# Flamingo-style gated attention and mixture of experts: another order of the attention part, and low halves of shared weights and rows by GpSimd

## The chip, the cores and the metric

One Trainium2 chip, one of its cores. The time is the device time of one launch in microseconds (us). Engines: TensorE (PE), VectorE (DVE), ScalarE (ACT), GpSimd (POOL), and SyncE (SP), which only issues DMAs.

## The reference

Input x is 4 x 256 rows of 256 values. `_layernorm` is over the last axis.

```
def _L0_xattn_ref(p, k_v, W_k, b_k, ln_gamma, ln_beta):
    kv = k_v @ W_k.T + b_k
    out = jnp.einsum('bij,bjd->bid', p, kv)
    sim = jnp.einsum('bid,bjd->bij', out, kv) * 256 ** (-0.5)
    sim = (sim - mean(sim)) * rsqrt(var(sim) + 1e-6) * ln_gamma + ln_beta
    return softmax(sim)

x = x + tanh(g_xattn[0]) * _L0_xattn_ref(_layernorm(x), ctx_512, W_k, b_k, ln_gamma, ln_beta)
x = x + tanh(g_ffn[0]) * moe(_layernorm(x))

def moe(x):                      # 8 experts, each row goes to its best 2
    logits = x @ router_w
    top_logits, top_indices = top_k(logits, 2)
    scores = softmax(top_logits)
    combined = sum over both of scores * (silu(x @ w1[e] left half) * (x @ w1[e] right half) @ w2[e])
    shared = silu(x @ w_gate) * (x @ w_up) @ w_down
    return combined + shared
```

## The kernel before

The 1024 rows lie as 8 tiles of 128 rows. They are worked in two halves of four tiles (`HT` = 4, `hf` = 0 and 1), so that the second half's attention runs beside the first half's shared experts. There is no scheduler: each engine has one program, written out by hand, and semaphores tie them together. Each engine works its list strictly in that order, so the order of the lines is the order of the work.

Precision. Products that matter are made from float16 halves: a float32 tensor w is scaled by a power of two, its high half is the float16 of it (ACT), its low half the float16 of what is left (DVE, one instruction with two inputs that computes raw * scale - high). A matrix product is then high*high + high*low + low*high, three float16 matmuls in one PSUM bank. For the shared weights `w_gate` and `w_up` (m = 0, 1) these are `wsh` and `wsl`, for the normed rows, transposed, `hTh` and `hTl`, and for the rows that are written to DRAM and gathered later by expert, `h_parts`.

Attention of a half: PE makes kv and the similarities (`values`, `keys`, `ctx_rows`, `similarity`), DVE takes their statistics (`sim_stats`, line 545), a reciprocal square root in 11 dependent steps (`rsqrt`, lines 454 to 463), scales (`scored`, line 548) and takes the maximum (`largest`, line 552), ACT takes the exponential (line 955), DVE divides (`weights`, lines 565 and 566) and adds to x (`attended`, line 569), takes statistics of the sum (`stats_of`, line 574), a second `rsqrt`, and norms the rows (`normed`, line 637). PE transposes them (`trans_h`, line 1149); ACT makes the high half (`hT_high`, line 970), DVE the low half (`hT_low`, line 631).

Shared experts: a list of 24 slots, `SLOTS`: for each half eight "up" slots (c = 0 to 7, twelve matmuls each of 512 columns, lines 1235 to 1237) and four "down" slots (line 1251). After a slot the lists `steps_before` and `steps_after` of DVE and ACT say what else is done there. An up slot ends in a silu by ACT (line 1025) and a product by DVE (`shared_product`, line 651), and the product frees the pair of PSUM banks. By `turn`, slot c = 3 of the first half takes the banks of c = 0. The weights' low halves are made by DVE in four column groups (`shared_low`, line 591, two instructions each): group 0 and 1 around `hT_low(0)`, group 2 after `softmax_in(HT, NT)`, group 3 after slot 4. The scale of m comes from a sum of squares (`shared_square`, line 911), a matmul with ones (`norm_shared`, line 1123), and three small DVE instructions (lines 503, 508, 509); the high halves are line 918 (`shared_high`), in two column halves for each m.

Between these, PE runs matmuls of zeros whose result nobody reads (`warm_up`, line 1069), 13, 10, 12 and 8 of them before the first up slot.

After slot 8 DVE works the routing (top two, prefix sums, table), after slot 22 the 23 blocks of 128 gathered rows begin: `up_side` (line 1180), `trans_a` (line 1188), `down` (lines 1198 and 1201). GpSimd makes constants at the start and then waits until about 95 us, where it issues the gathers of rows (line 401) and the additions to the output (line 426).

Of the kernel before, what the change touches and what calls it, by code (L numbers as in the profile page):

```python
# [5 lines left out]
def gated_attention_moe(nc, x, xT, ctx_w, bk, small, w1, w2, wg, wu, wd, out):  # L6
# [9 lines left out]
    P = 128  # L16
# [18 lines left out]

    FIXED = 3
# [17 lines left out]
    with ctx:  # L54
# [3 lines left out]
        def sem(name):  # L58
# [179 lines left out]
        sqs_ready, norms_done, scales_ready, highs_ready, lows_ready = (  # L238
            sem(n) for n in ("sqs_ready", "norms_done", "scales_ready", "highs_ready", "lows_ready"))
# [3 lines left out]
        h_high_ready, h_low_ready = sem("h_high_ready"), sem("h_low_ready")  # L243
# [160 lines left out]


# [24 lines left out]
        def _(dve):  # L430
# [109 lines left out]
            x_variance(0, HT)  # L540

# [8 lines left out]
            def largest(t):  # L550
                dve.wait_ge(z_ready, t + 1)
                dve.tensor_tensor_reduce(out=z_sb[:, t, :], in0=z_sb[:, t, :], in1=bet_sb, scale=1.0, scalar=3.0e38,
                                         op0=ALU.add, op1=ALU.min, accum_out=nmax[:, t:t + 1]).then_inc(max_ready, 1)

# [30 lines left out]
            def shared_low(g):  # L585

                cols = slice(g * GW, (g + 1) * GW)
                for m in range(2):
                    dve.wait_ge(highs_ready, g // 2 * 2 + m + 1)
# [4 lines left out]
            dve.wait_ge(gate_in, 16)  # L594
            link(dve.tensor_scalar(bet_sb, bet_sb, -1.0, None, ALU.mult))
# [20 lines left out]
            for t in range(HT):  # L616
                stats_of(t)
            settle()
            shared_scale(1)()
# [22 lines left out]
            shared_low(1)  # L642
            softmax_in(HT, NT)
            shared_low(2)
# [123 lines left out]
            def h_low(hf):  # L768
                tiles = slice(hf * HT, (hf + 1) * HT)
                dve.wait_ge(h_high_ready, hf + 1)  # L770
                dve.scalar_tensor_tensor(h_parts[:, tiles, 1, :], h_sb[:, tiles, :], H_SCALE, h_parts[:, tiles, 0, :],
                                         ALU.mult, ALU.subtract).then_inc(h_low_ready, 1)

# [577 lines left out]
```

## Time and profile before

| | us |
|---|---|
| Median of 3 runs | 223.57 |
| Lowest and highest | 223.05, 226.22 |
| The profiled execution's own time | 222.81 |
| Its span, first to last instruction | 221.0 |
| Mean granted TensorE clock, share of full | 0.987 |

In the profile a name like `wsl<-w1l,wscale_s,wsh` is output<-inputs, and L591 is line 591. The raw shared weights lie in `w1l` until they are used up, `mid` holds the similarities, `xT_sb` holds the normed rows (`h_sb`), `early` the products of the shared experts, and `w2l` the `h_parts`. A float32 matmul shows as two records for each instruction. "idle before <-X" is what ended an engine's idle time, and times with a start count from the start of the span.

### The profile page before, as it was taken

The numbers are of one execution on the slowest core, as the hardware profiler recorded it, in microseconds if no ns is written. First come the engines' busy times: TensorE is split into PE (matmuls) and PEld (weight loads), VectorE is DVE, ScalarE is ACT, GpSimd is POOL, SyncE is SP. The second block draws the span as 40 slices with busy tenths as digits, with TensorE's granted clock in tenths as the row PEclk, the third lists the DMA queues.
The fourth block names the chain that finished last, engine by engine and source line by source line (L and its number), as shares of the span: only waits on it lengthen the run. The fifth ranks groups of instructions, "written<-read, shape, count | busy, mean of one in ns | idle before, by whom it ended". The sixth has DMA issues, their size and how long they took to land.

```text
span 221.0 us, 4145 instructions
## 1 busy us (share of the span) xinstructions
PE 204.7 (93%) x1156; PEld 127.4 (58%) x1156; DVE 158.1 (72%) x471; ACT 129.7 (59%) x216; POOL 66.6 (30%) x69
## 2 busy tenths in 40 slices
PE   7998579999999989999999999999999999999960
PEld 2564233364798634557776676556656766665640
DVE  2679899997589899699338778878786764444440
ACT  2237929637896084629197888788875344344420
POOL 6000000000000000056102366737086858535432
PEclk9999699999999999999999999999999999999998
DMA  6999900000221620249825888979748586554233
GB/s 175 309 429 423 373 7 0 0 1 3 95 96 28 259 95 0 46 191 217 264 93 154 262 164 247 183 156 266 100 80 119 92 129 89 90 98 49 24 33 43
DMA packets 21896, 30.32 MB, mean 137 GB/s; under 512 B 13778, under 2 KB 17234, under 8 KB 20466
## 3 DMA queue, kind: packets, MB, share of 16 engines
q1 hardware_dynamic: 17312, 23.75, 34.3%
q0 software_dynamic: 4416, 6.03, 19.6%
q10 hardware_dynamic: 146, 0.27, 0.5%
q8 instruction: 11, 0.18, 0.3%
q14 instruction: 11, 0.09, 0.2%
HBM read 21.39 MB, written 5.64 MB: 122 GB/s over the span
## 4 chain that ended last, share of the span: by engine, by line
PE 69%; DVE 23%; ACT 2%; issue 2%; POOLq 1%; DVEq 0%
PE bank L1180 26%; PE bank L1198 8%; PE bank L1251 7%; PE bank L1201 4%; PE bank L1188 4%; PE bank L1235 4%; PE bank L1237 4%; PE bank L1236 4%; PE bank L1069 3%; DVE wsl L591 2%; DVE w1l L492 2%; DVE early L651 2%; PE bank L1138 2%; DVE mid L548 1%; DVE w2l L497 1%
## 5 line engine op out<-in xcount | busy, mean ns | idle before, releaser
L401 POOL DMA_INDIRECT mid<-h_rows,rows x23 | 25.7, 1116 | 111.1 <-DVE rows L766 91.2
L1180 PE MATMUL bank<-w1h,mid 128*128 x184 | 59.0, 379 | 0.0
L426 POOL DMA_INDIRECT out_rows<-early,rows x23 | 37.2, 1617 | 38.4 <-DMA out_rows<-early,rows 29.4
L1180 PE MATMUL bank<-w1l,mid 128*128 x92 | 34.9, 379 | 0.0
L815 DVE SCALAR_TENSOR_TENSOR xT_sb<-bank,act_e,sg 128x512 f32<-128x512 f32 x23 | 17.3, 750 | 20.7 <-PE bank L1180 20.7
L1251 PE MATMUL bank<-wd_sb,early 128*128 128x256 f32 x128 | 29.0, 382 | 0.4 <-DVE early L651 0.4
L1180 PEld LDWEIGHTS bank<-w1h,mid 128*128 128x128 f16 x184 | 18.4, 100 | 18.5
L1251 PEld LDWEIGHTS bank<-wd_sb,early 128*128 128x128 f32 x128 | 24.0, 190 | 4.6 <-DVE early L651 1.3
L997 ACT ACTIVATE sg<-bank,silu_e 128x512 f32<-128x512 f32 x23 | 15.8, 687 | 18.0 <-PE bank L1180 18.0
L1235 PE MATMUL bank<-hTh,wsh 128*128 128x512 f16 x64 | 24.3, 379 | 1.9 <-DVE x_sb L833 0.8
L1237 PE MATMUL bank<-hTh,wsl 128*128 128x512 f16 x64 | 24.2, 379 | 0.0
L1236 PE MATMUL bank<-hTl,wsh 128*128 128x512 f16 x64 | 24.2, 379 | 0.0
L1040 ACT ACTIVATE early<-bank,y_f 128x256 f32<-128x256 f32 x23 | 10.8, 468 | 20.4 <-PE bank L1201 19.2
L1198 PE MATMUL bank<-w2h,early 128*128 x88 | 20.5, 273 | 0.2 <-DVE early L845 0.2
L1198 PE MATMUL bank<-w2l,early 128*128 x88 | 20.5, 273 | 0.0
L492 DVE SCALAR_TENSOR_TENSOR w1l<-stage,wscale,w1h 128x1024 f16<-128x1024 f32 x16 | 20.3, 1276 | 0.0
L901 ACT ACTIVATE w1h<-stage,wscale 128x1024 f16<-128x1024 f32 x16 | 17.4, 1138 | 2.1 <-DVE wscale L472 2.1
L845 DVE SCALAR_TENSOR_TENSOR early<-early,bank 128x512 f16<-128x512 f16 x22 | 15.1, 685 | 3.7 <-ACT early L1032 3.4
L891 ACT ACTIVATE w1h<-stage 128x1024 f16<-128x1024 f32 x16 | 16.7, 1045 | 0.0
L855 DVE SCALAR_TENSOR_TENSOR early<-bank,y_f,early 128x256 f32<-128x256 f32 x23 | 11.0, 479 | 7.1 <-ACT early L1040 7.1
L1069 PE MATMUL bank<-warm 128*128 128x512 bf16 x43 | 14.0, 492 | 1.3 <-DVE warm L512 1.3
L1032 ACT ACTIVATE early<-bank 128x512 f16<-128x512 f32 x22 | 13.1, 597 | 3.0 <-issue 2.0
(212 smaller groups left out, 323.3 us busy)
## 6 DMA issues: line engine op xcount, KB each, us to landing
stage<-in_w SPq DMA_DIRECT2D x8, 1024.0 KB, 5.2
stage<-in_w SPq DMA_DIRECT2D x8, 512.0 KB, 5.6
xT_sb<-in_xT SPq DMA_DIRECT2D x2, 512.0 KB, 6.9
x_sb<-in_x SPq DMA_DIRECT2D x2, 512.0 KB, 8.2
w1l<-in_wg SPq DMA_DIRECT2D x1, 1024.0 KB, 10.8
w1l<-in_wu SPq DMA_DIRECT2D x1, 1024.0 KB, 12.6
wd_sb<-in_wd SPq DMA_DIRECT2D x1, 1024.0 KB, 19.4
h_rows<-w2l SPq DMA_DIRECT2D x2, 512.0 KB, 2.6
```

The source lines that it names most:

```text
L401: pool.indirect_dma_start(out=xg[b % NX], out_offset=None, in_=h_dram, in_offset=bass.IndirectOffsetOnAxis(ap=rows[:, b:b + 1], axis=0)).t ...
L426: pool.indirect_dma_start(out=out, out_offset=bass.IndirectOffsetOnAxis(ap=rows[:, b:b + 1], axis=0), in_=ysb[b % 3], in_offset=None, comp ...
L492: dve.scalar_tensor_tensor(w1l[:, e, k, :], stage[:, e % 2, k * F2:(k + 1) * F2], wscale[:, e, 0:1], w1h[:, e, k, :], ALU.mult, ALU.subtra ...
L815: dve.scalar_tensor_tensor(act[:, :], bank[2][:, :], act_e[:, bass.ds(e, 1)], sg, ALU.mult, ALU.mult).then_inc(act_ready, 1)
L901: se.activation(w1h[:, e, k, :], stage[:, e % 2, k * F2:(k + 1) * F2], ACT.Copy, scale=wscale[:, e, 0:1]).then_inc(high1_ready, 1)
L1069: pe.matmul(bank[b][:, :], warm[:, 0:P], warm[:, :], start=True, stop=True)
L1180: last = pe.matmul(bank[(0, 2)[side]][:, :], x_[s][:, k * P:(k + 1) * P], w_[:, bass.ds(e, 1), k, side * F:(side + 1) * F].rearrange("p a ...
L1198: pe.matmul(y[:, 0:D], aTh[:, c * P:(c + 1) * P], w_[:, bass.ds(e, 1), c, :].rearrange("p a d -> p (a d)"), start=(c == 0 and w_ is w2h), ...
L1235: pe.matmul(b[:, :], wh_, hTh[:, k, cols], start=(k == 0), stop=False)
L1236: pe.matmul(b[:, :], wh_, hTl[:, k, cols], start=False, stop=False)
L1237: last = pe.matmul(b[:, :], wl_, hTh[:, k, cols], start=False, stop=(k == KC - 1))
L1251: last = pe.matmul(bank[Y_BANK[n_down % 3]][:, 0:D], saT[:, m, c * P:(c + 1) * P], wd_sb[:, m, :], start=(m == 0), stop=(m == SC - 1))
```

## The change

Lines of the diff that only name semaphores are left out.

1. GpSimd makes the low halves of column groups 1, 2 and 3 of both shared weights (`shared_low_here`), each with two instructions: raw * scale in place, then minus the high half. DVE keeps group 0. GpSimd also makes the low halves of the rows for DRAM (`h_low_here`), in the same way, in place of DVE's `h_low`.
2. DVE: the first half's softmax takes the first maximum before the second score; its division comes in two pairs of tiles; the small steps of the weights' scales move into the pauses of `rsqrt` and of `weights`; the sign change `rs` moves behind `hT_low(0)`.
3. ACT: the square sum of m = 0 comes before the second `keys`, that of m = 1 after the squares of the similarities; three of four `shared_high` come before the first transposes and the fourth after slot 1; ACT norms two of the first four tiles (`ACT_TILES` = 2).
4. PE: `similarity` of the first half before `values(1)`; 12 and 6 matmuls of zeros in place of 10, 12 and 8; the first up slot in another order (`first_up`), which starts with what needs only `hTh`.

```diff
@@ gpsimd @@
+            def shared_low_here(g, m):
+                cols = slice(g * GW, (g + 1) * GW)
+                raw = raws[:, m * NS:(m + 1) * NS].rearrange("p (k f) -> p k f", k=KC)[:, :, cols]
+                pool.wait_ge(highs_ready[m], g // 2 + 1)
+                pool.tensor_scalar(raw, raw, wscale_s[:, m:m + 1], None, ALU.mult).then_inc(scaleds_here, 1)
+                count[0] += 1
+                pool.wait_ge(scaleds_here, count[0])
+                pool.tensor_tensor(wsl[:, m, :, cols], raw, wsh[:, m, :, cols], ALU.subtract).then_inc(lows_here_ready, 1)
+
+            def h_low_here(hf):
+                tiles = slice(hf * HT, (hf + 1) * HT)
+                pool.wait_ge(h_high_ready, hf + 1)
+                pool.wait_ge(hT_done, KC * (hf + 1))
+                pool.tensor_scalar(h_sb[:, tiles, :], h_sb[:, tiles, :], H_SCALE, None, ALU.mult).then_inc(h_scaled, 1)
+                pool.wait_ge(h_scaled, hf + 1)
+                pool.tensor_tensor(h_parts[:, tiles, 1, :], h_sb[:, tiles, :], h_parts[:, tiles, 0, :], ALU.subtract).then_inc(h_low_ready, 1)
+
+            for g in range(1, GROUPS):
+                for m in range(2):
+                    shared_low_here(g, m)
+            for hf in range(2):
+                h_low_here(hf)
@@ vector @@
-            between = [x_stats(t) for t in range(HT, NT)]
-            rsqrt(rs[:, 0:HT], var[:, 0:HT], 0, HT, between, negative=True)
-            assert not between
-            softmax_in(0, HT)
+            rsqrt(rs[:, 0:HT], var[:, 0:HT], 0, HT, [x_stats(t) for t in range(HT, NT)], negative=True)
+            softmax_first()
             x_variance(HT, NT)
-            shared_exponent(0)()
-            settle()
+            weights(0, 2, [shared_exponent(0)])
             shared_scale(0)()
-            weights(0, HT)
-            for t in range(HT):
-                attended(t)()
-            shared_exponent(1)()
+            attended(0)()
+            attended(1)()
+            weights(2, HT)
+            attended(2)()
+            attended(3)()
             for t in range(HT):
                 stats_of(t)
-            settle()
-            shared_scale(1)()
             settle()
             norm_variance(0, HT)
...
-            rsqrt(rh[:, :], var[:, :], 0, NT)
+            idle = lambda: None
+            rsqrt(rh[:, :], var[:, :], 0, NT, [idle] * 3 + [shared_exponent(1), idle, shared_scale(1)])
             norm_offset(0, HT)
-            link(dve.tensor_scalar(rs[:, HT:NT], rh[:, HT:NT], -1.0, None, ALU.mult))
...
             def normed(hf):
                 dve.wait_ge(rh_ready, hf + 1)
-                for t in range(hf * HT, (hf + 1) * HT):
+                for t in range(hf * HT, hf * HT + (HT if hf else HT - ACT_TILES)):
...
             normed(0)
             shared_low(0)
             hT_low(0)
-            shared_low(1)
+            link(dve.tensor_scalar(rs[:, HT:NT], rh[:, HT:NT], -1.0, None, ALU.mult))
             softmax_in(HT, NT)
-            shared_low(2)
             weights(HT, NT)
...
             steps_before = {
-                8: [lambda: h_low(1)],
...
-                4: [lambda: shared_low(3)],
-                5: [lambda: h_low(0)],
@@ scalar @@
             values(1)
+            shared_square(0)
             keys(1)
             rows_out(1)
             se.wait_ge(gate_in, 16)
             se.activation(tanhs[:, :], gates, ACT.Tanh).then_inc(tanh_ready, 1)
-            shared_square(0)
...
             exponentials(0, HT)
-            shared_square(1)
             for t in range(HT, NT):
...
-            for m in range(2):
-                shared_high(m, 0)
+            shared_square(1)
+            shared_high(0, 0)
+            shared_high(0, 1)
+            shared_high(1, 0)
+            se.wait_ge(rh_ready, 1)
+            se.wait_ge(x1_ready, HT)
+            for t in range(HT - ACT_TILES, HT):
+                se.activation(h_sb[:, t, :], x_sb[:, t, :], ACT.Identity, scale=rh[:, t:t + 1], bias=offh[:, t:t + 1]).then_inc(h_too_ready, 1)
...
             hT_copy(0)
-            for m in range(2):
-                shared_high(m, 1)
             exponentials(HT, NT)
...
             steps_after = {
+                1: [lambda: shared_high(1, 1)],
@@ tensor @@
-            values(1)
             for t in range(HT):
                 similarity(t)
+            values(1)
...
-            warm_up(10, 7)
+            warm_up(12, 7)
             pe.wait_ge(scales_ready, 1)
             norm_shared(1)
             pe.wait_ge(exp_ready, HT)
-            warm_up(12, 7)
+            warm_up(6, 7)
             trans_h(0)
-            warm_up(8, 7)
+
+            def first_up():
+                gate, up = bank[G_BANK[0]][:, :], bank[U_BANK[0]][:, :]
+                for m, b in ((0, gate), (1, up)):
+                    for k in range(KC):
+                        pe.wait_ge(hTh_ready, k + 1)
+                        pe.wait_ge(highs_ready[m], 1)
+                        pe.matmul(b, wsh[:, m, k, 0:P], hTh[:, k, 0:512], start=(k == 0), stop=False)
+                    pe.wait_ge(lows_ready, m + 1)
+                    for k in range(KC):
+                        pe.matmul(b, wsl[:, m, k, 0:P], hTh[:, k, 0:512], start=False, stop=False)
+                for k in range(KC):
+                    pe.wait_ge(hTl_ready, k + 1)
+                    for m, b in ((0, gate), (1, up)):
+                        last = pe.matmul(b, wsh[:, m, k, 0:P], hTl[:, k, 0:512], start=False, stop=(k == KC - 1))
+                last.then_inc(sup_done, 1)
+
...
-                    if hf == 0 and c % 2 == 0:
-                        pe.wait_ge(lows_ready, 2 * (c // 2 + 1))
+                    if hf == 0 and c in (2, 4, 6):
+                        pe.wait_ge(lows_here_ready, c)
```

How the lists of the engines stand before and after, at three places. DVE before, from the first half's statistics to the second softmax (`wsl` is the low half, `r_y`, `r_p`, `r_q` are of `rsqrt`):

```order
L457 TENSOR_TENSOR r_p<-r_y 128x8
L462 SCALAR_TENSOR_TENSOR r_q<-r_p,var 128x8
L463 SCALAR_TENSOR_TENSOR rh<-r_q,r_y 128x8
L583 SCALAR_TENSOR_TENSOR offh<-rh,mvh 128x4
L626 TENSOR_SCALAR rs<-rh 128x4
L637 TENSOR_SCALAR xT_sb<-x_sb,rh,offh 128x256 x4
L591 SCALAR_TENSOR_TENSOR wsl<-w1l,wscale_s,wsh 128x2x256 x2
L631 SCALAR_TENSOR_TENSOR hTl<-bank,hTh 128x512 x2
L591 SCALAR_TENSOR_TENSOR wsl<-w1l,wscale_s,wsh 128x2x256 x2
L548 SCALAR_TENSOR_TENSOR mid<-bank,rs,params 128x256 x2
```

And DVE now, at the same place:

```order
L486 TENSOR_TENSOR r_p<-r_y 128x8
L491 SCALAR_TENSOR_TENSOR r_q<-r_p,var 128x8
L492 SCALAR_TENSOR_TENSOR rh<-r_q,r_y 128x8
L623 SCALAR_TENSOR_TENSOR offh<-rh,mvh 128x4
L671 TENSOR_SCALAR xT_sb<-x_sb,rh,offh 128x256 x2
L631 SCALAR_TENSOR_TENSOR wsl<-w1l,wscale_s,wsh 128x2x256 x2
L665 SCALAR_TENSOR_TENSOR hTl<-bank,hTh 128x512 x2
L676 TENSOR_SCALAR rs<-rh 128x4
L579 SCALAR_TENSOR_TENSOR mid<-bank,rs,params 128x256 x2
```

DVE norms two tiles in place of four, makes one pair of `wsl` there in place of two, and `rs` stands behind `hTl`.

ACT before, from the first half's exponentials (`mid`, `esum`) to the second half's:

```order
L911 ACTIVATE wsh,sumsq_s<-w1l 128x2048
L955 ACTIVATE mid,esum<-mid,nmax 128x256 x4
L911 ACTIVATE wsh,sumsq_s<-w1l 128x2048
L963 ACTIVATE mid,ssim<-bank 128x256 x4
L918 ACTIVATE wsh<-w1l,wscale_s 128x2x512 x2
L970 ACTIVATE hTh<-bank 128x512 x2
L975 ACTIVATE mid<-bank 128x512 x2
L918 ACTIVATE wsh<-w1l,wscale_s 128x2x512 x2
L955 ACTIVATE mid,esum<-mid,nmax 128x256 x4
```

ACT now:

```order
L979 ACTIVATE mid,esum<-mid,nmax 128x256 x4
L986 ACTIVATE mid,ssim<-bank 128x256 x4
L935 ACTIVATE wsh,sumsq_s<-w1l 128x2048
L942 ACTIVATE wsh<-w1l,wscale_s 128x2x512 x3
L994 ACTIVATE xT_sb<-x_sb,offh,rh 128x256 x2
L999 ACTIVATE hTh<-bank 128x512 x2
L1004 ACTIVATE mid<-bank 128x512 x2
L979 ACTIVATE mid,esum<-mid,nmax 128x256 x4
```

The third high half (of three) and the two normed tiles stand ahead of `hTh`, and the squares of the similarities ahead of the square sum.

GpSimd now, behind its constants (before, the first gather of rows followed at once; the pair of L416 and L419 comes six times, that of L425 and L427 twice):

```order
L401 AFFINE_SELECT before<-before 128x128
L416 TENSOR_SCALAR w1l<-w1l,wscale_s 128x2x256
L419 TENSOR_TENSOR wsl<-w1l,wsh 128x2x256
L416 TENSOR_SCALAR w1l<-w1l,wscale_s 128x2x256
L419 TENSOR_TENSOR wsl<-w1l,wsh 128x2x256
```

```order
L425 TENSOR_SCALAR xT_sb<-xT_sb 128x1024
L427 TENSOR_TENSOR w2l<-xT_sb,w2l 128x4x256
L425 TENSOR_SCALAR xT_sb<-xT_sb 128x1024
L427 TENSOR_TENSOR w2l<-xT_sb,w2l 128x4x256
L405 DMA mid<-h_rows,rows 128x512 x7
```

All sixteen stand ahead of the gathers in GpSimd's list.

## Rows read from the trace of the kernel before

**Rows 1.** The page, parts 1 and 4: busy time, and the chain by engine.

```profile
PE 204.7 (93%) x1156; PEld 127.4 (58%) x1156; DVE 158.1 (72%) x471; ACT 129.7 (59%) x216; POOL 66.6 (30%) x69
...
PE 69%; DVE 23%; ACT 2%; issue 2%; POOLq 1%; DVEq 0%
```

**Rows 2.** The chain of waits from 22 to 43 us: start us, length us, what.

```profile
22.59 1.90 ACT wsh L911 x2
...
25.23 0.16 DVE nexp_s L503
25.39 1.32 DVE stats L574 x4
...
26.73 0.15 DVE wscale_s L508
...
27.67 0.18 DVE r_y L454
...
30.16 1.38 DVE xT_sb L637 x4
31.54 1.32 DVE wsl L591 x2
32.86 1.20 DVE hTl L631 x2
...
38.33 1.33 DVE wsl L591 x2
...
40.04 1.67 DVE x_sb L569 x4
41.71 0.67 DVE early L651
...
42.43 0.39 PE bank L1235
```

**Rows 3.** The chain later: routing and the first block.

```profile
63.99 0.24 DVE logit L657
...
77.78 0.49 DVE x_sb L833
...
108.88 2.61 PE bank L1180 x12
```

**Rows 4.** Timeline, TensorE and ACT: start us, length us, engine, line, operation [idle before].

```profile
19.65 2.32 PE L1069 MATMUL bank<-warm 128*128 128x512 bf16 x10
...
25.05 4.06 PE L1069 MATMUL bank<-warm 128*128 128x512 bf16 x12
...
25.82 2.25 ACT L918 ACTIVATE wsh<-w1l,wscale_s 128x1024 f16<-128x1024 f32 x2
...
30.63 1.41 PE L1149 MATMUL bank<-ident,xT_sb 128*128 128x128 f32 x8 [1.52 <-DVE xT_sb L637]
...
34.21 0.38 PE L1235 MATMUL bank<-hTh,wsh 128*128 128x512 f16 x1 [0.45 <-DVE hTl L631]
```

**Rows 5.** TensorE in windows: busy us (count), granted clock, DMA share, GB/s.

```profile
24.20:24.40 0.20, 0.00 (x0) 0.78 0.97 410
...
27.60:27.80 0.20, 0.20 (x2) 0.69 0.36 123
```

**Rows 6.** Timeline, ACT from 38 us.

```profile
38.52 0.49 ACT L955 ACTIVATE mid<-mid,nmax 128x256 f32<-128x256 f32 x1
...
39.13 1.28 ACT L1025 ACT_TABLE_LOAD   x1
...
40.42 0.69 ACT L1025 ACTIVATE sg<-bank,up_f 128x512 f32<-128x512 f32 x1
```

**Rows 7.** Timeline, TensorE at the sixth up slot.

```profile
52.46 0.38 PE L1235 MATMUL bank<-hTh,wsh 128*128 128x512 f16 x1 [0.39 <-DVE wsl L591]
```

**Rows 8.** GpSimd's groups at the start: busy us, mean ns.

```profile
L376 POOL MEMSET early<- 1x1024 f32 x1 | 0.9, 944 | 0.0
L397 POOL TENSOR_SCALAR_AFFINE_SELECT before<-before 128x128 bf16<-128x128 bf16 x1 | 0.3, 299 | 0.0
```

More of the change, by code:

```diff
@@ L33, in gated_attention_moe @@
     NB = (TOPK * T + E * (P - 1)) // P
+    ACT_TILES = 2
     FIXED = 3
@@ L237, in gated_attention_moe @@
         order_ready = sem("order_ready")
-        sqs_ready, norms_done, scales_ready, highs_ready, lows_ready = (
-            sem(n) for n in ("sqs_ready", "norms_done", "scales_ready", "highs_ready", "lows_ready"))
+        sqs_ready, norms_done, scales_ready, lows_ready = (
+            sem(n) for n in ("sqs_ready", "norms_done", "scales_ready", "lows_ready"))
+        highs_ready = [sem(f"highs_ready{m}") for m in range(2)]
+        scaleds_here, lows_here_ready = sem("scaleds_here"), sem("lows_here_ready")
+        h_scaled = sem("h_scaled")
         hTh_ready, hTl_ready = sem("hTh_ready"), sem("hTl_ready")
@@ L403, in gather @@
                                         ).then_inc(xg_in[b % NX], 16)
+            count = [0]
+            def shared_low_here(g, m):
[18 more added lines that the diff above has]
+                h_low_here(hf)
             pool.wait_ge(h_out, 64)
@@ L540, in _ @@
             x_variance(0, HT)
+            dve.wait_ge(gate_in, 16)
+            link(dve.tensor_scalar(bet_sb, bet_sb, -1.0, None, ALU.mult))
             def sim_stats(t):
@@ L553, in largest, with softmax_first @@
                                          op0=ALU.add, op1=ALU.min, accum_out=nmax[:, t:t + 1]).then_inc(max_ready, 1)
+            def softmax_first():
+                for t in range(HT):
+                    scored(t)
+                    if t == 0:
+                        largest(0)
+                    elif t > 1:
+                        largest(t - 1)
+                largest(HT - 1)
             def softmax_in(a, b):
@@ L588, in shared_low @@
                 for m in range(2):
[L589 removed]
+                    dve.wait_ge(highs_ready[m], g // 2 + 1)
                     raw = raws[:, m * NS:(m + 1) * NS].rearrange("p (k f) -> p k f", k=KC)
@@ L766, in slot_rows @@
                 dve.tensor_scalar(rows[:, :], padrow[:, :], float(T), None, ALU.add).then_inc(rows_ready, 1)
[L768 to L772, printed above, removed]
             def second_stats():
@@ L917, in shared_high @@
                 raw = raws[:, m * NS:(m + 1) * NS].rearrange("p (k f) -> p k f", k=KC)
-                se.activation(wsh[:, m, :, cols], raw[:, :, cols], ACT.Copy, scale=wscale_s[:, m:m + 1]).then_inc(highs_ready, 1)
+                se.activation(wsh[:, m, :, cols], raw[:, :, cols], ACT.Copy, scale=wscale_s[:, m:m + 1]).then_inc(highs_ready[m], 1)
             se.dma_start(wk_sb[C:C + 1, :], bk).then_inc(bk_in, 16)
@@ L1146, in trans_h @@
                         pe.wait_ge(sact_ready, 3)
-                    pe.wait_ge(h_ready, hf * HT + t + 1)
+                    if hf == 0 and t >= HT - ACT_TILES:
+                        pe.wait_ge(h_too_ready, t - (HT - ACT_TILES) + 1)
+                    else:
+                        pe.wait_ge(h_ready, hf * (HT - ACT_TILES) + t + 1)
                     for k in range(KC):
@@ L1224, in _ @@
                         pe.wait_ge(hT_ready, KC)
-                    if hf == 0 and c % 2 == 0:
-                        pe.wait_ge(lows_ready, 2 * (c // 2 + 1))
+                    if hf == 0 and c in (2, 4, 6):
+                        pe.wait_ge(lows_here_ready, c)
                     if hf and c in (1, 2):
                         pe.wait_ge(sum_ready, HT)
-                    if n_up in (0, SC):
+                    if n_up == SC:
                         pe.wait_ge(hTl_ready, KC * (hf + 1))
                     cols = slice(hf * 512, (hf + 1) * 512)
-                    for m, b in ((0, bank[G_BANK[turn(hf, c)]]), (1, bank[U_BANK[turn(hf, c)]])):
+                    if n_up == 0:
+                        first_up()
+                    for m, b in () if n_up == 0 else ((0, bank[G_BANK[turn(hf, c)]]), (1, bank[U_BANK[turn(hf, c)]])):
                         for k in range(KC):
@@ L1237, in _ @@
                             last = pe.matmul(b[:, :], wl_, hTh[:, k, cols], start=False, stop=(k == KC - 1))
-                    last.then_inc(sup_done, 1)
+                    if n_up:
+                        last.then_inc(sup_done, 1)
                     n_up += 1
```

7 lines of the change are left out of this document (3 added, 4 removed).

## The prediction, made before the changed kernel was timed

> **What bounds the kernel now.** I read the page first: PE is busy 93% of the span and holds 69% of the chain that ended last, DVE 23% of it [rows 1]. So PE is the bound over the span, and the question is where DVE is. The chain of waits in order of time says it: from 22 to 42.4 us nearly every step is DVE's [rows 2], and PE waits for it before the first up slot (34.21 us [rows 4]) and again before slot c = 3 (42.43). Behind that PE waits for DVE twice in the shared experts: some 0.5 us at 52.46, released by `wsl` [rows 7], and some 0.9 us at 78.3, behind the routing that starts at 63.99 when PE's router is done and ends with the sum at 77.78 [rows 3]. The second wait hangs on PE's own router and moves with it. From 108.88 the blocks of rows are PE's work. So what the change can bring is how much earlier slots c = 3 and c = 6 start, since all behind them follows PE; what it does to DVE or ACT elsewhere brings nothing.
>
> **The change part by part.** Times are those of the profiled execution, with GpSimd's work costing DVE nothing and PE at its full clock; both are then put in question.
>
> *To the first norm.* Before, DVE begins `rsqrt` at 27.67 and the norm at 30.16 [rows 2]. The wait for the scale of m = 1 goes: line 503 came at 25.23, 0.42 us after DVE had ended `attended`. The scale steps behind the statistics, 26.71 to 26.95 [rows 2], go into pauses of `rsqrt` (-0.24, and I add 0.1 there). `rs` goes behind `hTl` (-0.1). The second pair of divisions adds a reciprocal, a product and their pauses (+0.45), but the first pair no longer waits for the fourth exponential (-0.35). The first maximum ahead of the second score leaves a hole on DVE (+0.1). `similarity` ahead of `values(1)` brings the statistics forward by the little that ACT's copy of oT leaves (-0.15). Sum -0.7: the norm starts at 29.5.
>
> *The first norm to the second softmax.* Two of four tiles go to ACT: -0.69, half of the 1.38 of line 637 [rows 2]. ACT is free for them: its exponentials end at 22.6, then come squares of 1.5 in all, the square sum 1.9 [rows 2] and three high halves of 1.12 each [rows 4], and the last waits for the scale of m = 1 near 28.3, so all end near 29.4. If these slip by 0.1 or 0.2 it costs the same on the third transpose. `wsl` of group 0 (1.32) stays, then `hTl` starts at 29.5 + 0.7 + 1.3 = 31.5 in place of 32.86 and ends at 32.7. ACT's `hTh` for it is ready by then, since PE transposes from 29.9 (before, eight in 1.41 with the waits for DVE's four tiles [rows 4]; 1.1 without). The next pair of `wsl` (1.32; before there were three such pairs up to 40 us, of which one stands in the rows at its place and the last at 38.33) is GpSimd's now, `rs` adds 0.2: second softmax at 32.9 in place of 35.38, -2.5.
>
> *To c = 3.* The third pair of `wsl` (1.33 at 38.33 [rows 2]) goes too, but then the last exponential is what is late: before it ran at 38.52 and ended at 39.11 [rows 6], now 2.5 earlier, so the division starts at 36.65 in place of 39.65. That is -3.0. `attended` 1.67 and the first product 0.7 follow [rows 2]: the banks are free at 39.5. PE must have done three up slots by then: it starts with `hTh` at 31.5, its twelve matmuls with pauses for `hTh`, `wsl` and `hTl` end near 34.3, and 24 more at 0.217 (2.61 for 12 [rows 3]) end at 39.5. So c = 3 starts at 39.5 in place of 42.43, -2.9, and PE has no slack there.
>
> *Behind it.* The first silu needs a table load of 1.28 and 0.69 for itself [rows 6], from 36.6: 38.6, hidden under `attended`. `shared_high(1, 1)`, 1.1 us of ACT, now stands between the silus of c = 1 and c = 2; it is hidden, as c = 5 takes the banks only at 46.4 and needs DVE's fourth product by then (45.9 by my count: 2.0 of statistics, two products of 0.7, a second `rsqrt` of 2.3, the first having taken 27.67 to 29.9). The wait at 52.46 was for a pair of `wsl` [rows 7], which DVE no longer has: -0.5. `h_low` (twice 1.2) leaves DVE in places where PE did not wait for it; nothing. Sum of all: -3.4.
>
> *GpSimd's own work.* No row shows it at this kind of work. The nearest are 0.944 us for a fill of 1024 elements and 0.299 for a masked copy of 128 [rows 8]. An operation of 512 elements is then between 0.47 and 1.2 with one input, and one with two between 0.47 and 2.4. I take 0.6 and 1.2, near the fill's rate per operand, so 1.8 for a pair, with 3.6 as the upper end. Groups 1 and the first of 2 run from about 27.2 (first high half done) to 34; the last three pairs start at about 41, when `shared_high(1, 1)` is done, and are wanted by c = 4 (one) and by c = 6 (all three) at 49 to 51: room for 2.6 to 3.3 each. So at my value they are hidden; at the upper end they come 1 to 3 us late. The two pairs for the rows (3.6 each) end some 20 us ahead of the gathers that read them.
> By the Trainium skill (GPSIMD Engine Reference, Performance versus the Vector engine) an addition of 2048 float32 takes GpSimd 4497 ns, by which 512 would be an estimate of 1.1 us; the sum would stay.
>
> *The clock.* Before, PE's warm-up ended at 21.97 [rows 4] and the granted clock fell from 2.4 to 1.2 GHz at 24.3, after 2.3 us of nothing; it came back at 27.7, some 2.6 us after the second warm-up began at 25.05 [rows 4, 5]. Now the twelve matmuls end at 23.4 and the square sum of m = 1 comes at 26.1: 2.7 us of nothing again. Then six matmuls follow, at the low level 2.6 us long, to 29.4; before there were twelve here and eight more behind the transposes. Work to the first up slot is thin: transposes, and pauses. I take it that the clock falls and is not back before PE has worked on for a similar 2.7 us in the up slots. Cost: the transposes take 2.1 in place of 1.1, which puts `hTl` 0.9 later, PE's first matmul at 32.4, and to 35.1 it does 6 matmuls at 0.43; the 30 left take 6.4 at 0.217: c = 3 at 41.5, -0.9 in place of -2.9, while DVE (40.4) is no longer the bound. With the 0.5 at c = 6: **-1.4**. If the clock holds it is -3.4; these are the ends of this term, both possible with nothing else changed.
>
> So the forecast: 222.81 - 1.4 = 221.4 for an execution like the profiled one. That one lies 0.76 under the median of the runs shown, so against the median 223.57 - 1.4 = 222.2 us.
>
> **The rivals.**
> 1. *GpSimd stops DVE.* Both read SBUF, and it may be that one with two operands there waits until the other's instruction is over. Nothing in the trace of before speaks for or against: GpSimd's reading work ends at 4.6 us, ahead of DVE's first sum. What it would do: the first pair starts at 27.2 in the middle of `rsqrt`, whose multiplications read two small tensors in SBUF. Each time one ends, GpSimd's waiting instruction goes first and DVE's next waits for its 0.6 or 1.2 us: +1.5 on the norm. The pair of `wsl` behind it meets group 1: about 1.0 and 0.6 more. The 3.0 gained at the division are used up and c = 3 starts at 42.5, +0.1. The next `rsqrt` (at 46 us) meets the last two pairs: 2.0 more, product of c = 3 at 51.0 in place of 49.3 needed, so c = 5 waits 1.7; less the 0.5 at c = 6: +1.2, 224.8 us. PE has slack here, so the low clock adds nothing. It turns to slower when GpSimd's two instructions together take over some 1.4 us; at 3.6 a pair it is about +3.
> The Trainium skill states this as a rule (SBUF — State Buffer, rules for kernel authors): with two SBUF inputs on VectorE while the GpSimd operation reads SBUF, "the second one to issue" blocks until the first is done. No row here bears on it.
> 2. *The clock holds, nobody is stopped.* For it: in 27.7 to 31.1 of before PE was also idle for 1.5 us ahead of the transposes [rows 4] and the clock stayed. -3.4, 220.2 us.
> 3. *GpSimd is late.* If a pair takes 3.6 us or more, c = 6 waits for it: about +2 on the forecast, 224 us. Against it: it needs twice my value.
> The change also does what it says in every part: nothing of the second half's attention is moved off the path but `rs` and the low halves.
>
> **How the numbers follow.** Forecast 0.40, GpSimd stops DVE 0.35, the clock holds 0.20, GpSimd late 0.05. Range: down to 219.8, under the clock's rival by the uncertainty of its small terms; up to 226.0, which takes in the first rival with GpSimd at up to 2.5 a pair; beyond lie its upper prices. Two per cent, about what a measurement of this kernel can tell from no change, is 4.5 us: faster is under 219.1, slower over 228.0. No case reaches either without its end prices: faster 0.05 (the clock's rival with a further stall gone), slower 0.03 (the first rival at GpSimd's upper end), same 0.92.
>
> **What would show it.** Right: the norm (now at lines 671 and 994) starts near 29.5, the second softmax near 33 to 34, the first up matmul near 32.4 with a granted clock of 0.5 for some of 27 to 35 us, c = 3 near 41.5, no wait at c = 6, and the first block near 107.5 in place of 108.88. Rival 1: a `rsqrt` step of DVE beginning or ending with a GpSimd instruction and lasting far over 0.17 us, norm at 31 or later. Rival 2: granted clock of 1.0 from 27 on and the first block at 105.5. Rival 3: PE waiting for GpSimd's line 419. Wrong altogether would be a wait for ACT ahead of the transposes, which now has high halves, two tiles and `hTh` in one row: each microsecond it is late there moves PE and DVE alike.

## The result, and the profile after

| | before | changed |
|---|---|---|
| Median, 20 runs each, us | 223.04 | 226.77 |
| Lowest, us | 222.0 | 225.24 |
| Ratio to before | 1 | 1.0156, 95% interval 1.013 to 1.0182 |
| Profiled execution: time, span, us | 222.81, 221.0 | 226.32, 224.6 |

The changed kernel is 1.6% slower. The medians are over all runs, the ratio over those in the chip's faster state (four of the changed kernel's 20 fell in its slower one), so the two differ slightly. The page after, parts 1 and 4, answers to [rows 1]:

```profile
PE 204.2 (91%) x1143; PEld 127.2 (57%) x1144; DVE 159.6 (71%) x463; ACT 130.6 (58%) x218; POOL 92.9 (41%) x85
...
PE 66%; DVE 24%; DMA 4%; issue 2%; ACT 1%; POOLq 1%; SPq 0%; DVEq 0%
```

GpSimd went from 66.6 to 92.9 us of busy time; DVE, which was to be relieved, went from 158.1 to 159.6. The groups of GpSimd's new work follow, in the view of groups (busy us in all, mean ns of one):

```profile
L416 POOL TENSOR_SCALAR w1l<-w1l,wscale_s 128x512 f32<-128x512 f32 x6 | 9.4, 1569 | 30.9 <-ACT wsh L942 30.9
L419 POOL TENSOR_TENSOR wsl<-w1l,wsh 128x512 f16<-128x512 f32 x6 | 7.0, 1174 | 0.5
L425 POOL TENSOR_SCALAR xT_sb<-xT_sb 128x1024 f32<-128x1024 f32 x2 | 5.6, 2786 | 5.7 <-ACT w2l L1010 5.7
L427 POOL TENSOR_TENSOR w2l<-xT_sb,w2l 128x1024 f16<-128x1024 f32 x2 | 4.3, 2132 | 0.2
```

A pair for a column group takes 1.57 + 1.17 = 2.7 us, not the 1.8 that the prediction took. The chain of waits of the changed kernel up to slot c = 6 answers to [rows 2]: start us, length us, what.

```profile
27.17 0.49 DVE r_y L483
...
31.20 1.82 DVE xT_sb L671 x2
...
35.09 1.10 PE bank L1256 x2
...
48.51 1.10 DVE r_y L492
...
51.50 2.69 DVE xT_sb L671 x4
54.20 0.67 DVE early L684
...
54.91 0.39 PE bank L1286
```

DVE comes to `rsqrt` at 27.17, 0.5 us earlier than the 27.67 of before, about as forecast. Then it loses what it had won: the norm starts at 31.20 in place of 30.16, two tiles take 1.82 where four took 1.38, and the first up matmul is at 35.09 in place of 34.21 [rows 4]. The loss is in steps that should take 0.17 us. DVE's timeline shows them, with GpSimd's beneath it (start us, length us):

```profile
27.17 0.48 DVE L483 TENSOR_SCALAR r_y<-var 128x8 int32<-128x8 int32 x1
...
27.89 0.17 DVE L486 TENSOR_TENSOR r_p<-r_y 128x8 f32<-128x8 f32 x1
...
28.77 1.01 DVE L491 SCALAR_TENSOR_TENSOR r_q<-r_p,var 128x8 f32<-128x8 f32 x1
...
30.21 0.56 DVE L491 SCALAR_TENSOR_TENSOR r_q<-r_p,var 128x8 f32<-128x8 f32 x1
...
31.20 1.81 DVE L671 TENSOR_SCALAR xT_sb<-x_sb,rh,offh 128x256 f32<-128x256 f32 x2
```

```profile
26.95 1.57 POOL L416 TENSOR_SCALAR w1l<-w1l,wscale_s 128x512 f32<-128x512 f32 x1 [22.37 <-ACT wsh L942]
28.60 1.15 POOL L419 TENSOR_TENSOR wsl<-w1l,wsh 128x512 f16<-128x512 f32 x1
30.07 1.56 POOL L416 TENSOR_SCALAR w1l<-w1l,wscale_s 128x512 f32<-128x512 f32 x1 [0.32 <-ACT wsh L942]
31.71 1.15 POOL L419 TENSOR_TENSOR wsl<-w1l,wsh 128x512 f16<-128x512 f32 x1
```

The `r_q` of 28.77 ends at 29.78, when GpSimd's subtraction of 28.60 ends (29.75). The `r_y` of 27.17 and the `r_q` of 30.21 end 0.70 us after GpSimd's L416 has begun, and steps in the rest of L416, like that of 27.89, take their 0.17: L416 holds DVE at its beginning only, L419 all through. Slot c = 3 starts at 44.4 (two slots of 12 matmuls behind 39.16) in place of 42.43: the first matmul was 0.9 us later, and the first slot took 4.1 us in place of 2.6, at the low clock shown below. PE did not wait for DVE there. The same kinds of step are held again in the second `rsqrt` (the 1.10 at 48.51, while L419 runs from 48.42) and the second norm (2.69 in place of 1.38), and so c = 6 starts at 54.91 in place of 52.46 [rows 7]: 2.45 us lost there. The routing starts at 66.46 in place of 63.99, its step `dlt` is held for another 0.5 by L427, and the first block starts 2.86 us later [rows 3]:

```profile
66.46 0.24 DVE logit L690
...
67.40 0.66 DVE dlt L694
...
111.74 2.61 PE bank L1212 x12
```

The clock also fell, as the windows of TensorE show (stretch, its length, PE's busy time, the granted clock):

```profile
30.00:31.00 1.00, 0.00 (x0) 0.93 0.00 0
31.00:32.00 1.00, 0.17 (x1) 0.50 0.00 0
...
37.00:38.00 1.00, 1.00 (x5) 0.65 0.00 0
```

A granted clock of 0.50 is 1.2 GHz. It was at that level from 30.9 to 37.7 us, after PE had been idle from 27.6 to 31.8: the transposes and most of the first up slot (35.09 to 39.15) ran so. It had also been at that level from about 20.6 to 24.0.

### The profile page after: what moved, and what is told of

Its sections match the earlier page's. It is cut to its first block, busy times and chain, and to the rows that moved or that the text cites. A ratio compares the mean times of both kernels' runs of the same rounds, so it can differ in the third digit from the quotient of the medians.

```text
span 224.6 us, 4137 instructions
## 1 busy us (share of the span) xinstructions
PE 204.2 (91%) x1143; PEld 127.2 (57%) x1144; DVE 159.6 (71%) x463; ACT 130.6 (58%) x218; POOL 92.9 (41%) x85
## 4 chain that ended last, share of the span: by engine, by line
PE 66%; DVE 24%; DMA 4%; issue 2%; ACT 1%; POOLq 1%; SPq 0%; DVEq 0%
PE bank L1212 24%; PE bank L1230 7%; PE bank L1303 6%; PE bank L1233 4%; PE bank L1220 4%; PE bank L1286 4%; DMA mid<-mid 4%; PE bank L1288 3%; PE bank L1287 3%; PE bank L1098 3%; DVE early L684 2%; DVE xT_sb L671 2%; DVE w2l L526 2%; DVE r_q L491 1%; DVE w1l L521 1%
## 5 line engine op out<-in xcount | busy, mean ns | idle before, releaser
L455 POOL DMA_INDIRECT out_rows<-early,rows x23 | 37.9, 1647 | 38.4 <-DMA out_rows<-early,rows 32.3
L405 POOL DMA_INDIRECT mid<-h_rows,rows x23 | 25.1, 1090 | 50.9 <-DVE rows L799 30.6
L1286 PE MATMUL bank<-hTh,wsh 128*128 128x512 f16 x60 | 22.8, 379 | 2.1 <-DVE x_sb L857 1.1
L1288 PE MATMUL bank<-hTh,wsl 128*128 128x512 f16 x60 | 22.7, 379 | 0.0
L1287 PE MATMUL bank<-hTl,wsh 128*128 128x512 f16 x60 | 22.7, 379 | 0.0
L416 POOL TENSOR_SCALAR w1l<-w1l,wscale_s 128x512 f32<-128x512 f32 x6 | 9.4, 1569 | 30.9 <-ACT wsh L942 30.9
```

Of the source, the lines that this page charges most:

```text
L405: pool.indirect_dma_start(out=xg[b % NX], out_offset=None, in_=h_dram, in_offset=bass.IndirectOffsetOnAxis(ap=rows[:, b:b + 1], axis=0)).t ...
L455: pool.indirect_dma_start(out=out, out_offset=bass.IndirectOffsetOnAxis(ap=rows[:, b:b + 1], axis=0), in_=ysb[b % 3], in_offset=None, comp ...
L1286: pe.matmul(b[:, :], wh_, hTh[:, k, cols], start=(k == 0), stop=False)
L1287: pe.matmul(b[:, :], wh_, hTl[:, k, cols], start=False, stop=False)
L1288: last = pe.matmul(b[:, :], wl_, hTh[:, k, cols], start=False, stop=(k == KC - 1))
```

## The experiments

Two theories stood against each other: A, GpSimd's instructions hold DVE's; B, the new order with its thin warm-up and the low clock is what costs. Ratios are to the kernel before, with 95% intervals. "First block" is where the first up matmul of the blocks starts in the profiled execution; it was 108.88 before and 111.74 in the changed kernel.

| run | ratio | interval | first block, us |
|---|---|---|---|
| e1 order only | 1.0013 | 0.9985 to 1.004 | 108.14 |
| e2 GpSimd only | 1.0132 | 1.0102 to 1.0162 | 111.74 |
| e3 changed, warm | 1.0133 | 1.0103 to 1.0162 | 111.33 |
| e4 GpSimd waits | 1.0129 | 1.0089 to 1.0169 | 110.35 |
| e5 reads alone | 1.0231 | 1.0206 to 1.0256 | 113.39 |
| e6 fills alone | 1.0208 | 1.0182 to 1.0233 | 113.24 |
| e7 order, warm | 1.0041 | 1.0011 to 1.0072 | 110.07 |
| e8 lows moved | 1.0064 | 1.0036 to 1.0092 | 109.30 |
| e9 as e8, 13 warm-ups | 1.0016 | 0.9985 to 1.0046 | 108.96 |
| e10 order, rows by GpSimd | 1.0078 | 1.0048 to 1.0108 | 109.82 |
| e11 order, weights by GpSimd | 1.0116 | 1.008 to 1.0152 | 110.88 |

### e1: the new order alone

```diff
 # the changed kernel
-            for g in range(1, GROUPS):
-                for m in range(2):
-                    shared_low_here(g, m)
-            for hf in range(2):
-                h_low_here(hf)
             hT_low(0)
+            shared_low(1)
             link(dve.tensor_scalar(rs[:, HT:NT], rh[:, HT:NT], -1.0, None, ALU.mult))
             softmax_in(HT, NT)
+            shared_low(2)
+                4: [lambda: shared_low(3)],
+                5: [lambda: h_low(0)],
+                8: [lambda: h_low(1)],
             hT_copy(0)
+            shared_high(1, 1)
-                1: [lambda: shared_high(1, 1)],
-                        pe.wait_ge(lows_here_ready, c)
+                        pe.wait_ge(lows_ready, c + 2)
```

> The new order alone: GpSimd has none of the new work, DVE makes all low halves of the shared weights (groups 1 and 2 where it made them before) and of the rows, and the fourth high half stands where it stood before. If GpSimd stopping DVE is the cause (theory A), DVE's rsqrt runs free again: the norm starts near 29.5, and the kernel is 1 to 2 us faster than before, 221 to 222.5 us. If the new order with its thinner warm-up and the low clock is the cause (theory B), the granted clock is 0.5 around 31 to 37 us here too and the kernel stays slower than before by 1.5 us or more.

Measured: 222.88 us beside 222.51 of before, no difference. Neither theory's number came: the loss is gone, so A holds against B, but the gain that I expected of the order is not there. The windows of TensorE and the chain of waits of e1 say where it went:

```profile
26.00:28.00 2.00, 2.00 (x6) 0.50 0.29 99
...
34.00:36.00 2.00, 2.00 (x7) 0.56 0.00 0
```
```profile
28.54 0.18 DVE rh L487
...
31.84 1.10 PE bank L1262 x2
...
50.25 1.33 DVE wsl L626 x2
...
51.72 0.38 PE bank L1292
```

DVE's `rsqrt` ends at 28.7 and the first up matmul is at 31.84, 2.4 us earlier than before. The clock is at 1.2 GHz from about 25.5 to 35.8, so the first slot ends at 36.56 (36.8 before). From there PE and DVE are level: c = 3 starts at 41.74 (42.43 before), and the pair of `wsl` ahead of c = 6 holds it at 51.72 (52.46 before). What is left at the first block is 0.74 us.

### e2: GpSimd's work alone, in the old order

```diff
 # the kernel before, with shared_low_here and h_low_here of the change on GpSimd
-            shared_low(1)
             softmax_in(HT, NT)
-            shared_low(2)
-                4: [lambda: shared_low(3)],
-                5: [lambda: h_low(0)],
-                8: [lambda: h_low(1)],
-                        pe.wait_ge(lows_ready, 2 * (c // 2 + 1))
+                        pe.wait_ge(lows_ready, 2)          # c = 0
+                        pe.wait_ge(lows_here_ready, c)     # c = 2, 4, 6
```

> The old order alone, with GpSimd making the low halves of groups 1 to 3 and of the rows. Theory A: GpSimd's first pair starts near 27 us inside rsqrt, steps of it last 0.5 to 1.1 us, and the first up slot starts 1.5 to 2.5 us later than the 34.2 of before; what DVE saves later (two pairs, 2.7 us) gives part back; 1 to 3 us slower than before. Theory B: the 20 warm-up matmuls are there and the clock holds, so it is as fast as before or up to 2 us faster.

Measured: 1.3% slower, and the first block at the very place of the changed kernel, 111.74. The loss comes with GpSimd's work: the time is within what A gave, and B's is out. A's first up slot was too early: it starts at 37.7, 3.5 us later than before, in place of 1.5 to 2.5. The chain of waits of e2 shows why:

```profile
31.55 1.14 DVE xT_sb L663
...
34.70 3.16 PE bank L1090 x8
```

The transposes came 2.1 us later, behind the held `rsqrt` and the held first tile of the norm. The 12 matmuls of zeros ahead of them did not keep the clock up here either: PE was idle from 27.4 to 32.7, the clock was at 1.2 GHz from 30.7 to 37.5, and the 8 matmuls of zeros behind the transposes took 3.4 us in place of 1.9. From there PE works without a pause up to the routing. So here the holding costs through the late, slow start of PE, in the changed kernel through c = 6, and that both first blocks lie at 111.74 is chance.

### e3: the changed kernel with more matmuls of zeros

```diff
-            warm_up(6, 7)
+            warm_up(22, 7)
             trans_h(0)
+            warm_up(2, 7)
```

> The changed kernel with 22 matmuls of zeros in place of 6 ahead of the first transposes and 2 behind them, so that PE idles for well under 2 us there. Theory A: the clock holds, transposes and first slots are quicker, but DVE's bound at c = 6 (the second rsqrt and norm under GpSimd) stays, so at most 0.5 to 1 us is won. Theory B: 2.5 to 4 us faster than the changed kernel, as fast as before or faster.

Measured: 225.58 beside 226.77 of the changed kernel in its own runs, ratios 1.0133 and 1.0156 with intervals that overlap; the first block 0.41 us earlier. The clock was at full from 30 us on, and still c = 6 started at 54.53 (54.91 in the changed kernel), since DVE's steps were held as before. The clock is worth some 0.4 us there: A's number.

### e4: GpSimd starts when the first `hTl` is made

```diff
+            pool.wait_ge(hTl_ready, KC)
             for g in range(1, GROUPS):
                 for m in range(2):
                     shared_low_here(g, m)
```

> The changed kernel with GpSimd's work started only when DVE has made hTl of the first half, so the first rsqrt, norm and group 0 run without GpSimd. Theory A: the norm starts near 29.5, the first up slot near 33; but six pairs of 2.8 us from 34 end near 51 and all lie over the second softmax and rsqrt, so c = 2, c = 4 or c = 6 wait: between 1 us faster and 1 us slower than the changed kernel. Theory B: little change in the first up slots, since the clock is what holds them.

Measured: 226.24, ratio 1.0129. The first `rsqrt` ran free (the norm at 29.23), but the six pairs then lay over the second half: `attended` took 3.08 us in place of 1.67 and the second norm 2.49 in place of 1.38:

```profile
29.23 0.42 DVE xT_sb L672
...
38.52 3.08 DVE x_sb L610 x4
...
50.34 2.49 DVE xT_sb L672 x4
...
53.54 0.39 PE bank L1287
```

So moving GpSimd's work in time moves the loss. More than half of what DVE does from 28 to 52 us is of kinds that are held; not held were the products of the slots, `hTl`, `scored` and `stats_of`.

### e5 and e6: what holds DVE

One other cause was open, called C: that the loss comes from work which waits for GpSimd's results or was moved with them, not from DVE being held. Both kernels here are the kernel before, whole. GpSimd writes to a part of `w1l` that nobody reads at the time. e5 computes the six pairs into it; e6 fills it, with nothing read:

```diff
+                    pool.tensor_scalar(mine, raw, wscale_s[:, m:m + 1], None, ALU.mult).then_inc(own_step, 1)
+                    n_own += 1
+                    pool.wait_ge(own_step, n_own)
+                    pool.tensor_tensor(low_own, mine, wsh[:, m, :, cols], ALU.subtract).then_inc(own_step, 1)
```

```diff
+                    for n in (1700, 1250):
+                        pool.memset(own_h[:, 0:n], 0.0).then_inc(own_step, 1)
+                        n_own += 1
+                        pool.wait_ge(own_step, n_own)
```

> The kernel before, whole, with GpSimd computing the six pairs for column groups 1 to 3 as well, into a part of w1l that nobody reads then: nobody waits for them and no engine has less to do. If GpSimd's reading instructions stop DVE (theory A), steps of both rsqrt last 0.5 to 1.1 us in place of 0.17, the norm starts 1.2 to 1.8 us later than 30.2, and the kernel is 2 to 4 us slower. If the loss came only from waiting for GpSimd's results or from the moved work (theory C), it is as fast as before.

> The kernel before, whole, with GpSimd filling the same place by twelve fills of 1700 and 1250 float16, about as long (1.6 and 1.2 us) and at the same times as the pairs, but reading nothing. If only GpSimd's reading stops DVE's reading, DVE's steps keep 0.17 us and the time is that of before within 0.5 us. If any GpSimd instruction stops DVE, it is slower like the run with reads.

Measured: e5 is 2.3% slower (227.9 us) and e6 2.1% (227.41). That is the price of the holding with nothing given back. For e5, A's mechanism was right and C is out: nobody waits for those results. A's numbers were not: it gave 2 to 4 us, and 5 were lost. The norm starts at 31.12, 0.9 us later than before where 1.2 to 1.8 were expected, and the second `rsqrt` (from 50.3) ran free, since GpSimd had ended at 50.2. Held in its place were the first norm (2.29 in place of 1.38), two of the maxima, a pair of `wsl`, the division (0.92 in place of 0.23) and `attended` (2.03 in place of 1.67). The time of e6 is that of the branch by which fills hold DVE as well, but they hold it more selectively than either branch said: some kinds of instruction fully, others not at all. The timelines of e6, GpSimd and DVE:

```profile
27.05 5.48 POOL L413 MEMSET w1l<- 128x1700 f16 x4 [22.47 <-ACT wsh L929]
```
```profile
27.28 1.30 DVE L591 TENSOR_SCALAR var<-mvh 128x4 f32<-128x4 f32 x1
...
28.82 0.97 DVE L465 TENSOR_SCALAR r_y<-var 128x8 int32<-128x8 int32 x1
29.82 1.54 DVE L466 TENSOR_SCALAR r_y<-r_y 128x8 int32<-128x8 int32 x1
31.39 0.17 DVE L468 TENSOR_TENSOR r_p<-r_y 128x8 f32<-128x8 f32 x1
```

During fills `tensor_scalar` from SBUF to SBUF is held to the end of the fill (1.30, 0.97 and 1.54 in place of 0.17), however small it is, while `tensor_tensor` and `scalar_tensor_tensor` with two operands in SBUF go on at 0.17 (that of 31.39, with the last fill running to 32.5). These three steps and one more (1.41 at 47.67) lost 4.5 us; the first block came 4.36 later. In e5 it is the other kind as well:

```profile
28.34 1.08 DVE L474 TENSOR_TENSOR r_p<-r_y 128x8 f32<-128x8 f32 x1
29.45 0.17 DVE L479 SCALAR_TENSOR_TENSOR r_q<-r_p,var 128x8 f32<-128x8 f32 x1
29.65 0.55 DVE L480 SCALAR_TENSOR_TENSOR r_y<-r_q,r_y 128x8 f32<-128x8 f32 x1
```

The 1.08 ends at 29.42, with the subtraction that GpSimd had begun at 28.25. So there are two kinds of collision: `tensor_scalar` between SBUF tensors with any GpSimd instruction, even one that only writes, and instructions with two SBUF operands with a GpSimd instruction that reads. By the Trainium skill (SBUF — State Buffer, Who interferes with whom) these are one exclusive lock, taken by an instruction in a two-port mode against every GpSimd operation, and by one with two SBUF inputs only against a GpSimd operation that reads; who issues second waits. The traces of e5 and e6 agree with what was held in each. No run shows in which mode a `tensor_scalar` ran: the norm took 0.34 us for a tile of 256 elements, as long as the statistics of the same tile (1.33 for four). And the traces differ in one thing: L416 held DVE for its first 0.70 us of 1.57 only.

### e7, e8, e9: can the order be made to pay?

e7 is e1 with 22 and 2 matmuls of zeros around the first transposes. e8 also moves two of DVE's steps:

```diff
             softmax_in(HT, NT)
-            shared_low(2)
-                0: [second_stats],
+                0: [lambda: shared_low(2), second_stats],
-                3: [lambda: normed(1)],
-                4: [lambda: shared_low(3)],
+                3: [lambda: shared_low(3), lambda: normed(1)],
```

> The new order alone, as in e1, with 22 matmuls of zeros ahead of the first transposes in place of 6 and 2 behind. If the low clock holds PE back in e1, transposes are quicker and slot c = 0 ends near 34.5 instead of 36.6; but c = 3 then waits for DVE's first product, which two pairs of wsl hold at about 42, so the whole is within 0.5 us of e1. If the clock were the only bound, it is 2 us faster than e1.

> As e7, with DVE's group 2 of low halves behind the first product and group 3 ahead of the second norm. With the clock held and the pair off the way to the first product, c = 3 starts near 40.5 and the 0.5 us wait at c = 6 is gone: 1.5 to 2.5 us faster than before, 220 to 221 us. If c = 5 then waits for DVE, half of that.

Measured: e7 1.0041, e8 1.0064, both slower than before and e8 not the 1.5 to 2.5 us faster that I expected. By the ratios e7 is 0.6 us over e1, where at most 0.5 was expected. In e7 the 22 matmuls, partly at 1.2 GHz, lasted until 32.30, when the first normed tiles had long been there; in e8 until 31.07. And behind that DVE is the bound without a pause, as the chain of e8 shows:

```profile
31.88 0.61 ACT hTh L1003
...
41.23 0.66 DVE early L680
...
49.51 1.32 DVE wsl L626 x2
50.83 1.29 DVE xT_sb L666 x4
52.12 0.67 DVE early L680
...
52.84 0.39 PE bank L1291
```

Nearly every microsecond from `hTl` to the product that frees the banks of c = 6 is DVE's (1.1 are ACT's exponentials), wherever the pairs of `wsl` stand in it. e9 (13 matmuls of zeros, none behind) was to start the transposes near 29.5:

> As e8, with 13 matmuls of zeros ahead of the transposes in place of 22 and none behind. In e7 and e8 the 22 themselves held the transposes to 32.3 and 31.1 us, when the first normed tile was there at about 29.3. With 13 they start near 29.5 at either clock; everything that follows on DVE comes 1.5 us earlier than in e8, c = 6 near 51.3 in place of 52.8, and the kernel is 0.5 to 1.5 us faster than before if the clock holds, as fast as before if it falls to 1.2 GHz again.

Measured: 1.0016, no difference. Its 13 matmuls ran from 26.1 to 30.7 in the profiled execution, most at 1.2 GHz, so the transposes still waited for them; c = 6 started at 52.50. That is what was expected for a clock that falls. None of the four versions of the order alone beat the kernel before.

### e10 and e11: the two parts of GpSimd's work

e10 is e1 with `h_low_here` on GpSimd in place of DVE's `h_low`; e11 is the changed kernel with `h_low` back on DVE:

```diff
 # e10, against e1
+            for hf in range(2):
+                h_low_here(hf)
-                5: [lambda: h_low(0)],
-                8: [lambda: h_low(1)],
 # e11, against the changed kernel
-            for hf in range(2):
-                h_low_here(hf)
+                5: [lambda: h_low(0)],
+                8: [lambda: h_low(1)],
```

> The new order with only the rows' low halves by GpSimd, the weights' by DVE. The first rsqrt and the softmax meet no GpSimd instruction. What is left of theory A: two long pairs (2.8 and 2.1 us) at about 51 and 61 us, the second over the top two, where one step was held for 0.5 us in the changed kernel. So 0 to 1 us slower than e1, and at least 2 us faster than the changed kernel.

> The changed kernel with the rows' low halves back on DVE, the weights' on GpSimd. By theory A nearly all of the loss comes from the weights' pairs: the first block starts 2 to 3 us later than in e1, the kernel is 1.1 to 1.6% slower than before, and 0 to 1 us faster than the changed kernel.

Measured: e10 1.0078, 1.4 us over e1 by the ratios, more than the 0 to 1 expected, and 1.7 under the changed kernel, less than the 2 expected; e11 1.0116, as expected in all its numbers. In e10 two holdings cost: the pair of `wsl` at 50.76 took 2.11 us in place of 1.33, right ahead of c = 6 (53.00), and `dlt` 0.66 in place of 0.17:

```profile
50.76 2.11 DVE wsl L628 x2
...
53.00 0.38 PE bank L1286
...
65.47 0.66 DVE dlt L693
```

In e11 the first up matmul is at 34.69 against 31.84 in e1, and PE is in the chain without a break from there to the routing, so its loss lies ahead of the first slot. By first blocks e10 is 1.68 us behind e1 (109.82 against 108.14), e11 2.74 (110.88) and the changed kernel, with both parts, 3.60 (111.74). Not all of that is GpSimd's: the start of the first `rsqrt`, which the holding does not reach, is at 26.45 in e1, but at 26.92 in e10, 26.76 in e11 and 27.17 in the changed kernel. So the weights cost more than the rows, but how far the two add up is not shown.

## Why the prediction was wrong, point by point

The forecast was 222.2 us and the result 226.77, on the other side of no change and outside the range. Measured by the prediction's own two per cent it is no change, as given with 0.92. The rival "GpSimd stops DVE" was the case, with a price larger than I gave it.

- **"With GpSimd's work costing DVE nothing"**: this is the step that failed. The sum was built on it, and no row of before spoke for it; the rival had the mechanism, the place (inside `rsqrt`, then `wsl`, then the second `rsqrt`) and the threshold of 1.4 us a pair. At 2.7 us a pair it was far beyond that. Steps held in the changed kernel up to 35 us: 0.31 + 0.84 + 0.39 in `rsqrt`, about 1.1 in the norm, 0.4 in `wsl`, 3.0 in all; behind it 2.1 in the second `rsqrt` and 1.3 in the second norm. e1, e2 and e5 show the mechanism as the cause: take GpSimd's work away and the loss is gone, add it alone and the loss is there. What the forecast's gain would be with the low halves off DVE and nothing held, no run shows.
- **GpSimd's own price.** I took 0.6 + 1.2 us. The subtraction with two inputs was right at 1.17; the multiplication with one took 1.57, above the upper end of 1.2. That a one-input operation is the dearer of the two was not in the bounds.
- **The rival's price.** I gave it +1.2 us. Its terms came close: 1.5 in the first `rsqrt` (1.54 measured), 1.6 behind it (0.4 in `wsl` and 1.1 in the norm), 2.0 in the second `rsqrt` (2.1), the product of c = 3 at 51.0 (it ended at 51.5). What it lacked is a kind: I counted instructions with two operands in SBUF. The norm of the tiles, a `tensor_scalar` between SBUF tensors, is held as well. In the first half its 1.1 us made up, by luck, for what `wsl` lost less; in the second, just ahead of c = 6, its 1.3 are about what c = 6 is later than the rival had it (2.45 in place of 1.2). Behind that come 0.5 in `dlt` and 0.4 in the blocks. The measured rise of the median is 3.7 us.
- **To the first norm.** -0.7 forecast (the terms as written add up to -0.6). In the six runs with the new order and no GpSimd work yet, the norm starts between 28.93 (e1) and 29.66 (e8) in place of 30.16, so -0.5 to -1.2: right.
- **The first norm to c = 3.** The -2.9 there came for the most part from two pairs of `wsl` leaving DVE. With them on DVE (e1) only 0.7 of it is there; with them on GpSimd it is lost to the holding.
- **The clock.** That the transposes and the first up slot would run at 1.2 GHz was right, but in the changed kernel not by the hole that I named. That one, 23.4 to 26.1, was only 1.2 us long in the profiled execution (24.8 to 25.95), since the matmuls of zeros ahead of it had mostly run at 1.2 GHz, and the clock stayed up behind it; it fell at 30.9, in the hole of 27.6 to 31.8 that the held `rsqrt` and norm had stretched. In e1, where nothing was held, it fell at 25.5, after 2.9 us of nothing. Its cost was put at 2.0 us of the forecast's gain (the 30 matmuls at 0.217 in it are 6.5 us, not 6.4); in the changed kernel it was worth some 0.4 at the first block (e3), since DVE was the later one.
- **No wait at c = 6.** Wrong: c = 6 waited until 54.91, for the norm of the second half, which GpSimd held, and the product behind it.
- **Hidden where I said so.** The silus' table load, the fourth high half between two silus, and `h_low` leaving DVE brought or cost nothing that a row shows; what it cost was made by GpSimd's pairs for it, as e10 shows. GpSimd's results were in time: nobody waited for them.

What stays open: the blocks. From the first block to the last DMA issue the profiled executions took 106.1 to 106.7 us in most kernels (106.3 before, 106.7 changed), but 107.2 in e9, 107.8 in e4 and 108.2 in e11. There, as in the changed kernel by 0.6 us, PE waits for a transposed block of rows that SP issued behind a load of weights. The chain of e11:

```profile
152.27 1.15 DVE w2l L524
...
154.01 9.01 DMA mid<-mid
```

In e4 the chain also goes through two additions to the output (5.20 and 4.76 us). What sets this, and with it up to 2 us of a run's time, was not tried. It blurs e4, e9 and e11 above by its size, which is why first blocks stand beside the ratios.

## What to carry to other kernels

An idle GpSimd beside a busy VectorE is not free capacity: before moving elementwise work there, list what VectorE does in those microseconds, and count every instruction with two SBUF operands, and every `tensor_scalar` between SBUF tensors, as held for up to as long as a GpSimd instruction runs. Small dependent steps like a reciprocal square root are bad neighbours: a step of 0.17 us took 1.0 to 1.5 here. Where a chain is level between two engines, earlier starts at its head are worth nothing until work leaves the engine that is level with PE.

## What the runs showed of the hardware

- GpSimd's `tensor_scalar` of 128x512 float32, in place, with a scalar from memory, took 1.57 us, its `tensor_tensor` of the same size 1.17; of 128x1024 2.79 and 2.13.
- That `tensor_scalar` (128x512) held DVE's steps for its first 0.70 us only; `tensor_tensor` held them to its end.
- Fills by GpSimd, which read nothing, held DVE's `tensor_scalar` to their end (0.17 us became up to 1.54) and left `tensor_tensor` and `scalar_tensor_tensor` alone.
- DVE's norm of a 128x256 tile ran at 0.34 us alone and was held too: two tiles took 1.81 us.
